# Where the scatters, the first half's sums and the shared expert's rows stand in a Mamba and mixture-of-experts kernel

**Profile.** How to read it: one execution, slowest core, us unless ns; L and a number is a source line. 1 busy time by engine, 2 the same in 40 slices (tenths; PEclk the granted TensorE clock), 3 DMA queues, 4 the chain that set the end, 5 groups by cost and what they waited for, 6 DMA issues and landing times.

```text
span 2556.5 us, 29182 instructions; the slowest of 8 cores (2527.8 to 2556.5 us)
## 1 busy us (share of the span) xinstructions
PE 1566.9 (61%) x7736; PEld 760.3 (30%) x7736; DVE 1915.2 (75%) x1558; ACT 1568.9 (61%) x2879; POOL 350.8 (14%) x302
## 2 busy tenths in 40 slices
PE   3634345454554645545746576756688867579995
PEld 1211111111122211112322233234354533246662
DVE  1397999998969999999899999989798973310003
ACT  5645666555669667567876786686577744234443
POOL 0000000000000400000013011002644410212220
PEclk9856677776677877667868888879899988789997
DMA  9499465567776554682313145233467735979975
GB/s 198 136 142 153 84 108 96 92 120 151 170 166 139 69 123 107 110 188 78 115 33 96 60 150 192 80 104 129 141 226 234 246 136 190 251 244 313 304 250 209
DMA packets 83119, 391.91 MB, mean 153 GB/s; under 512 B 21354, under 2 KB 30186, under 8 KB 55176
## 3 DMA queue, kind: packets, MB, share of 16 engines
q0 software_dynamic: 26272, 183.69, 33.8%
q1 hardware_dynamic: 56680, 206.28, 25.8%
HBM read 420.42 MB, written 123.64 MB: 213 GB/s over the span
## 4 chain that ended last, share of the span: by engine, by line
issue 31%; PE 23%; DMA 18%; DVE 14%; ACT 11%; POOL 1%; SPq 1%; DVEq 1%; ACTq 0%; POOLq 0%
PE ps_y L1637 6%; DVE abv L1155 5%; PE ps_c L1685 5%; PE ps_a L1666 4%; DVE hv L1144 4%; DMA scr_y<-ysc,sinfo 4%; PE ps_f L1547 3%; DMA xt<-x 3%; PE ps_f L1585 3%; ACT abv L1441 3%; DMA bcrep<-scr_bc 2%; DMA wr<-scr_out 2%; DMA scr_x<-xt 1%; DMA wa<-scr_e 1%; PE ps_f L1561 1%
## 5 line engine op out<-in xcount | busy, mean ns | idle before, releaser
L1144 DVE TENSOR_TENSOR_SCAN hv<-abv 128x2056 f16<-128x2056 f16 x256 | 1136.6, 4440 | 69.2 <-ACT abv L1441 51.1
L1441 ACT ACTIVATE abv<-ds,kc 128x512 f16<-128x512 f16 x1024 | 654.4, 711 | 69.6 <-DVE hv L1144 51.1
L1637 PE MATMUL ps_y<-abv,km 128*128 128x512 f16 x1024 | 359.5, 487 | 509.4 <-DVE abv L1155 509.1
L1134 DVE TENSOR_TENSOR abv<-ds,bcrep 128x2048 f16<-128x2048 f16 x256 | 309.3, 1208 | 34.8 <-DVE ds L1129 15.8
L1155 DVE TENSOR_TENSOR abv<-hv,bcrep 128x2048 f16<-128x2048 f16 x256 | 312.0, 1219 | 9.1 <-DMA bcrep<-scr_bc 9.1
L1637 PEld LDWEIGHTS ps_y<-abv,km 128*128 128x128 f16 x1024 | 103.5, 112 | 697.7 <-issue 654.4
L1547 PE MATMUL ps_f<-xlnT,wr 128*128 128x512 bf16 x896 | 253.8, 438 | 32.7 <-ACT zr L1323 15.0
L1029 DVE BATCH_NORM_STATS2 bst<-ps_f 128x6 f32<-128x512 f32 x6 | 4.2, 698 | 301.5 <-PE ps_f L1707 294.2
L1685 PE MATMUL ps_c<-wa,hT 128*128 128x512 bf16 x800 | 199.8, 403 | 45.1 <-DMA wa<-scr_e 25.8
L1407 ACT ACTIVATE hT<-ps_a,b 128x256 bf16<-128x256 f32 x304 | 126.0, 470 | 118.6 <-PE ps_a L1666 116.5
L1419 ACT ACTIVATE ysc<-ps_c,sinfo 128x512 bf16<-128x512 f32 x120 | 81.4, 686 | 123.5 <-PE ps_c L1685 69.1
(11 more groups left out here) (230 smaller groups left out, 1935.4 us busy)
## 6 DMA issues: line engine op xcount, KB each, us to landing
wa<-scr_e POOLq DMA_DIRECT2D x68, 1024.0 KB
scr_e<-e_w POOLq DMA_DIRECT2D x30, 2048.0 KB
wr<-scr_in SPq DMA_DIRECT2D x24, 1024.0 KB
bcrep<-scr_e SPq DMA_DIRECT2D x20, 1024.0 KB
bcrep<-scr_bc SPq DMA_DIRECT2D x32, 512.0 KB, 12.6
xt<-x SPq DMA_DIRECT2D x30, 512.0 KB, 6.0
wr<-scr_out SPq DMA_DIRECT2D x14, 1024.0 KB
wa<-scr_e SPq DMA_DIRECT2D x12, 1024.0 KB, 26.5
```

Source lines behind the costliest of these rows:

```text
L1134: v.tensor_mul(bv[:, step % 2, :, 2:T + 2], wdt[:, s_ % 2, :].unsqueeze(1).broadcast_to((128, 4, T)), brep[:, 4 * j:4 * j + 4, :]).then_in ...
L1144: v.tensor_tensor_scan(hv[:].rearrange("p n t -> p (n t)"), av[:, step % 2].rearrange("p n t -> p (n t)"), bv[:, step % 2].rearrange("p n ...
L1441: inst = s.activation(av[:, step % 2, n, 2:T + 2], dtv[:, s_ % 2, :], ACT.Exp, scale=k_a[:, g, 4 * j + n:4 * j + n + 1])
L1637: inst = t.matmul(YB[:], k_eyh, bv[:, step % 2, n, 2:T + 2], start=False, stop=(j == 3 and n == 3))
```

**Old kernel.**

| | before |
|---|---|
| time, median of 2 | 2561.6 us (2560.64 to 2562.55) |
| the profiled execution's time | 2558.11 us |
| its span, slowest core | 2556.5 us (the eight: 2527.8 to 2556.5) |
| VectorE busy | 1915.2 us (75%) |
| TensorE busy | 1566.9 us (61%) |
| ScalarE busy | 1568.9 us (61%) |
| GpSimd busy | 350.8 us (14%) |
| scatters (L914) | 86.0 us x48, GpSimd idle before them 45.0 us |
| mean granted TensorE clock, slowest core | 0.798 |

**Reference program.**

```python
x = x + _layernorm(_L0_attn_ref(_layernorm(x), ...))    # in_proj, conv, silu, scan over 16 states, out_proj
x = x + _layernorm(_L0_ffn_ref(_layernorm(x), ...))

def _L0_ffn_ref(x, router_W, router_b, sW1, sb1, sW2, sb2, eW1, eb1, eW2, eb2):
    shared = jax.nn.relu(xt @ sW1 + sb1) @ sW2 + sb2
    probs = jax.nn.softmax(xt @ router_W + router_b, axis=-1)     # 15 experts
    top_p, top_i = jax.lax.top_k(probs, 3)
    cw = jnp.zeros((n, E)).at[jnp.arange(n)[:, None], top_i].set(top_p)
    h = jax.nn.relu(jnp.einsum('nd,edh->neh', xt, eW1) + eb1)
    ye = jnp.einsum('neh,ehd->ned', h, eW2) + eb2
    return (shared + jnp.einsum('ned,ne->nd', ye, cw)).reshape(b, l, d)
```

**Change tried.** Four things are moved. All eight sums of the first half stand behind the shared units, where the first two stood before and in the midst of them; the waits and PSUM banks follow. The load of a buffer's second block comes 4 steps after the first block's sum and no longer 5. The twelve scatters of a quarter are put in four tasks of three, for each of the first three quarters in steps of their own (1 or 2 apart); the last quarter's four tasks stay in one step. For the second half's sums, the shared expert's row of each block is loaded by a task of its own (`sh`) after the last unit that uses the buffer, and the load behind the last unit (`cg`) takes the other three rows.

```diff
--- before.py
+++ after.py
@@ -148,8 +148,7 @@
 def comb_steps():
     out = {}
     for b in range(8):
-        out[(0, b)] = (LAST + 5 if b == 0 else UNITS[S14].at[("w2", 1, 1)] if b == 1
-                       else UNITS[E0].at[("mT", 0)] - 8 + b)
+        out[(0, b)] = UNITS[E0].at[("mT", 0)] - 8 + b
         out[(1, b)] = END1 + 5 + b
     return out
 
@@ -247,7 +246,8 @@
             p.put(p.pe, a + 3, "rank", q - 1)
             p.put(p.act, a + 4, "ev_rank", q - 1)
             p.put(p.dve, a + 5, "r_slot", q - 1)
-            p.put(p.pool, a + 5 + (q < NQ), "scatter", q - 1)
+            for b in range(4):
+                p.put(p.pool, a + 6 + b * (1 + q % 2) if q < NQ else a + 5, "scatter", q - 1, b)
     for h in range(2):
         n = LAST - 26 if h == 0 else UNITS[E0].at[("w2", 0, 0)]
         p.put(p.pe, n, "cwT", h)
@@ -272,9 +272,8 @@
                     p.put(p.pool, at, "load", i, m, piece)
     for (h, b), s in comb_steps().items():
         p.put(p.pe, s, "comb", h, b)
-        first = (h, b) == (0, 0)
         p.put(p.dve, s + 1, "st4", h, b)
-        p.put(p.act, s + 1 + first, "norm4", h, b)
+        p.put(p.act, s + 1, "norm4", h, b)
         p.put(p.dve, s + 3, "fin", h, b)
     return p
 
@@ -574,7 +573,7 @@
             return (wa[:, 0, :], wa[:, 1, :], w_xr, w_wr)[b // 2][:, (b % 2) * 4096:(b % 2 + 1) * 4096]
 
         def banks(h, b):
-            return ((CB, FB, AB) if h == 0 else (FB, CB, AB))[b % 3]
+            return (FB, CB, AB)[b % 3]
 
         def fbk(task):
             return FB[od.f[task] % 2]
@@ -750,6 +749,18 @@
                 blk = 8 * h + b
                 sy.dma_start(xc(h, b), scr_x2[blk * 128:(blk + 1) * 128, :]).then_inc(d_xc[b], 16)
 
+            def load_sh(b):
+
+                last = [i for i, u in enumerate(UNITS) if u.buf == (0 if b < 4 else 2)][-1]
+                if b // 2 % 2 == 0:
+                    sy.wait_ge(p_w1, 4 * last + 4)
+                else:
+                    sy.wait_ge(p_c, 4 * last + 4)
+                for rw in range(2):
+                    sy.wait_ge(d_ys[rw], 16 * (last + 1))
+                sy.dma_start(cg(1, b)[:, 3 * D:4 * D], scr_y[1].rearrange("(t k) n -> t k n", k=4)[128 * b:128 * (b + 1), 3, :]
+                             ).then_inc(d_xc[b], 16)
+
             def load_cg(h, b):
 
                 if h == 0:
@@ -764,7 +775,9 @@
                     sy.wait_ge(d_ys[rw], 16 * done)
                 if h == 1:
                     sy.wait_ge(p_c, 4 * done)
-                sy.dma_start(cg(h, b), scr_y[h].rearrange("(t k) n -> t (k n)", k=4)[128 * b:128 * (b + 1), :]
+                k = 4 if h == 0 else 3
+                sy.dma_start(cg(h, b)[:, 0:k * D],
+                             scr_y[h].rearrange("(t k) n -> t (k n)", k=4)[128 * b:128 * (b + 1), 0:k * D]
                              ).then_inc(d_xc[b], 16)
 
             def store_out(h, b):
@@ -876,12 +889,14 @@
                         store_cw(*task[1:])
                     elif task[0] == "xc":
                         load_xc(*task[1:])
+                    elif task[0] == "sh":
+                        load_sh(task[1])
                     elif task[0] == "cg":
                         load_cg(*task[1:])
                     elif task[0] == "out":
                         store_out(*task[1:])
             for b in range(8):
-                sy.wait_ge(d_xc[b], 96)
+                sy.wait_ge(d_xc[b], 112)
             slow_sp(sy)
 
 
@@ -904,16 +919,15 @@
                                      bass.IndirectOffsetOnAxis(sinfo[:, x.half, 2 * x.expert + a, 0:1], 0)
                                      ).then_inc(d_xg[a], 16)
 
-            def scatter(q):
-                h, b0 = q // 2, 4 * (q % 2)
+            def scatter(q, tb):
+                h, b = q // 2, 4 * (q % 2) + tb
                 if q == 0:
                     g.wait_ge(d_zi, 32)
                 g.wait_ge(v_slot, q + 1)
-                for b in range(b0, b0 + 4):
-                    for k in range(3):
-                        g.indirect_dma_start(scr_si[h], bass.IndirectOffsetOnAxis(sli[:, h, k, b:b + 1], 0),
-                                             info[:, k, b, :], None).then_inc(d_sc, 16)
-                if q % 2 == 1:
+                for k in range(3):
+                    g.indirect_dma_start(scr_si[h], bass.IndirectOffsetOnAxis(sli[:, h, k, b:b + 1], 0),
+                                         info[:, k, b, :], None).then_inc(d_sc, 16)
+                if b == 7:
                     g.wait_ge(d_sc, 24 * 16 * (h + 1))
                     g.dma_start(sinfo[:, h], scr_si[h][0:NRT * 128, :].rearrange("(t p) c -> p t c", p=128)
                                 ).then_inc(d_si, 16)
@@ -980,7 +994,7 @@
                     elif task[0] == "y":
                         store_y(*task[1:])
                     elif task[0] == "scatter":
-                        scatter(task[1])
+                        scatter(task[1], task[2])
 
 
         def dve_prog(v):
@@ -1282,7 +1296,7 @@
                 mv = mv4[:, n % 2, :]
                 s.wait_ge(v_s4, n + 1)
                 rstd(mv)
-                s.wait_ge(d_xc[b], 48 * h + 32)
+                s.wait_ge(d_xc[b], 32 if h == 0 else 96)
                 s.activation(xc(h, b), xc(h, b), ACT.Identity, bias=mv[:, 2:3]).then_inc(a_n4, 1)
 
             def ev_lnT(q, tb):
@@ -1675,8 +1689,6 @@
                     t.wait_ge(e_done(i, 1, dh), 16 * LOAD_IX[i])
                 if dh == 0 and rw == 0:
                     t.wait_ge(a_relu, 4 * i + 4)
-                    if i == S14:
-                        t.wait_ge(v_out, 1)
                 n = 4 * i + 2 * dh + rw
                 if n >= 2:
                     t.wait_ge(a_cev, n - 1)
@@ -1688,18 +1700,16 @@
 
             def comb(h, b):
                 ps = banks(h, b)
-
-                done = (S14 if b == 0 else E0) if h == 0 else len(UNITS)
+                done = E0 if h == 0 else len(UNITS)
                 if b >= 3:
                     t.wait_ge(v_out, 8 * h + b - 2)
-                if b < 3 or h == 0 and b == 3:
-                    if ps is CB:
-                        t.wait_ge(a_cev, 4 * done)
-                    elif ps is AB:
-                        t.wait_ge(a_relu, 4 * done)
-                    elif h == 0:
-                        t.wait_ge(a_fev, od.f[("x3T", NQ - 1, 3)] + 1)
-                t.wait_ge(d_xc[b], 48 * h + 32)
+                elif ps is CB:
+                    t.wait_ge(a_cev, 4 * done)
+                elif ps is AB:
+                    t.wait_ge(a_relu, 4 * done)
+                elif h == 0:
+                    t.wait_ge(a_fev, od.f[("x3T", NQ - 1, 3)] + 1)
+                t.wait_ge(d_xc[b], 32 if h == 0 else 96)
                 t.wait_ge(a_fev, od.f[("cwT", h)] + 1)
                 for dh in range(2):
                     for k in range(4):
@@ -1924,15 +1934,17 @@
                             at = UNITS[S14].at[("w1", 0)] + 4
                         put_moe(at, "load", i, m, piece)
         for h in range(2):
-            put_moe([s_ for s_ in plan.pool for t_ in plan.pool[s_] if t_ == ("scatter", 2 * h + 1)][0], "cw", h)
+            put_moe([s_ for s_ in plan.pool for t_ in plan.pool[s_] if t_ == ("scatter", 2 * h + 1, 0)][0], "cw", h)
         for tb in range(2, 4):
             put_moe(UNITS[S14].at[("w1", 0)] + tb - 1, "x3", NQ - 1, tb)
         last_z = [u for u in UNITS if u.buf == 3][-1]
         for (h, b), s_ in comb_steps().items():
-            soon = LAST + 2 if b < 2 else UNITS[S14].at[("w1", 0)] if b < 4 else comb_steps()[(h, b - 4)] + 5
+            soon = LAST + 2 if b < 2 else UNITS[S14].at[("w1", 0)] if b < 4 else comb_steps()[(h, b - 4)] + 4
             put_moe(soon if h == 0 else last_z.at[("w2", 1, 1)] + 2, "xc", h, b)
             put_moe(soon if h == 0 else END1 + 3, "cg", h, b)
             put_moe(s_ + 3, "out", h, b)
+            if h == 1:
+                put_moe([u for u in UNITS if u.buf == (0 if b < 4 else 2)][-1].at[("w2", 1, 1)] + 3, "sh", b)
         for step_ in MOE_AT:
             MOE_AT[step_].sort(key=lambda k_: k_[0] == "load")
 
```

**Predicted.** It took VectorE to bound the scans, TensorE's waits for first-half sum loads the stretch behind the shared units, and sums after the last store the tail; 10 + 12 + 1.5, about 24 us saved, gave 2538 us (2516 to 2556).

**Effect.** The edit saved 1.1% of the run time.

| | before | after |
|---|---|---|
| time, median of 2 | 2561.6 us (2560.64 to 2562.55) | 2532.92 us (2530.82 to 2535.02) |
| ratio, 95% interval | | 0.9887 (0.9845 to 0.9929) |
| the profiled execution's time | 2558.11 us | 2530.82 us |
| its span, slowest core | 2556.5 us (core 7) | 2529.1 us (core 2) |
| mean of the eight cores' spans | 2544.2 us | 2522.1 us |

The kernel is 28.7 us faster by its medians (2561.6 - 2532.92), and the mean core 22.1 us. The slowest core is not the same in the two traces, and the time to the 193rd scan differs by up to 21 us from core to core, so the stages are compared as means of all eight. The marks are read from each core's timeline: the 209th scan, the last scan, the first matmul of the last output projection, the end of the second shared unit, the first matmul of the first routed unit behind it, the end of the last unit, and the span's end.

What follows compares the result with a forecast made beforehand.

Steps and rivals of the forecast that it cites:

- Scatters, 10 us: In the scans' stretch, three scatters to a step hold GpSimd's queue a quarter as long; 10 us won, the rest returning as smaller waits.
- Sums, 12 us: Behind the shared units, first-half sums: about 8.4 us of load and 4 us of the store's wait go, 12 in all.
- where they cost the same: Two more sums, about 2.6 us each, become exposed behind the shared units but leave those units at the same cost.
- One serial round of loads gone, 12 us: Behind the shared units, one of two serial load rounds goes: about 8.4 us load plus 4 us of store wait.
- One step less between a sum and its buffer's reload: Behind the shared units, the seventh load no longer waits for the fifth block's output; the eighth still stands behind it.
- one round each for the fifth to eighth sums: Slower case: stores and reloads four deep behind the shared units; two more rounds of 21.8 us would give about 2595 us.
- Tail, 1.5 us: After the last store, the first sum's 6.64 us load keeps three quarters of its bytes there; 1.5 us saved.

**Why the prediction was right, and where its parts were off.**

The main cause of the measured gain is the move of the first half's sums: with it alone, the output projection and the shared units took 81.2 us instead of 91.9, and the stretch behind them 67.1 instead of 68.6, together 12.2 us. The scatters in threes gave 7.7 us when they were done alone, and the shared expert's rows loaded beside the last units 0.7 to 1.6. The forecast was 2538 us (2516 to 2556), by 10 us for the scatters, 12 for the sums and 1.5 for the tail; 2532.92 us was measured. In the traces of the whole change the three are 8.5, 12.7 and 1.6 us, and the mean core is 22.1 us faster. The ratio's interval (0.9845 to 0.9929) is 18 to 40 us, and 22.1 lies in it. The median of the slowest core moved by 28.7 us; no stretch accounts for the other 6.6, and no run shows their cause. The two parts tried alone had ratios of 0.9981 and 0.9963, and their product of 0.994 is 14 us, on the low side but with intervals that meet; by their mean cores they gave 3.6 and 14.8 us.

- **Scatters, 10 us: right.** The wait was read from one instruction, 14.12 us of VectorE for ScalarE for a store that stood behind twelve scatters. It fell to 1.43 us, and a smaller one came back (3.51 us on one core with the scatters alone). The queue was held for 9 us by the first three scatters, a third of the 27 before and not the quarter that was forecast. That the piece had to be broken up, and not only put elsewhere, was shown by the same twelve scatters put behind the store: the next unit's weight load then stood behind them, VectorE waited 14.04 us by way of it, and nothing was won (372.3 us against 370.2). That the two earlier quarters' scatters cost nothing is so in the trace before: on core 7 no wait of VectorE of over 1.5 us stands beside their 28 us each. The stretch to the 193rd scan moved by 0.5 us, in which a few us would not show.
- **Sums, 12 us: right in sum, wrong in place.** The step that failed is that the two early sums leave the shared units, "where they cost the same". Two sums are 5.2 us of TensorE there, and 10.9 us were won. The first sum's normalising also stood in ScalarE's queue ahead of the norms and copies that the shared units waited for; with that work alone put later the stretch fell by 4.3 us. The last 1.4 us are not shown; the candidate is the second sum's normalising, behind which TensorE waited 1.52 us on one core. By its own account the forecast had 5.2 us leave this stretch and 6.8 the next one; it was 10.9 and 1.8. That the sum of 12 came out is luck: what was won here beyond the sums' own time (5.7 us) made up for what the next step lacked (5.0).
- **One serial round of loads gone, 12 us: wrong.** The forecast took one of two reloads out of the path behind the shared units. A store and two reloads are still in it (8.23, 13.30 and 7.08 us in the chain, together 28.6, where 13.40, 8.39 and 7.49 made 29.3). The stretch fell by 1.8 us, or by 7.0 us if the 5.2 us of the two sums that came into it are counted. It varied by 3.9 us between runs with the same code, so neither is a sharp figure. What changed is in front of these three: on one core before, the store in the path stood in the sync queue behind a reload that waited for an earlier store, and left 8.5 us late; after, on another core, it left at once. That this is the gain of all eight isn't shown.
- **One step less between a sum and its buffer's reload: named, but its worth far too small.** The forecast had it only as the seventh load no longer waiting for the fifth block's output, a part of its 12 us. With the sums moved and the reloads left 5 steps behind, all four reloads ran one after the other, and the stretch behind the shared units took 94.4 us against 67.1. That is the mechanism that the forecast gave as its way to a slower kernel, "one round each for the fifth to eighth sums", and it was 4 steps that kept it out. A step of 3 did no better (70.6 us): the stores then ran one after the other.
- **Tail, 1.5 us: in keeping with it, at the edge of what shows.** A quarter of the bytes of the first load (6.64 us) was to go from behind the last store, which by bytes is 1.7 us and not 1.5. 50.9 us became 49.3, and the first load took 5.59 us instead of 6.31 on the same core. The kernels tried without this part had 50.0 to 50.9 us there, so 0.7 to 1.6 us is what can be said. VectorE's 3.2 us for each block bound the rest of the tail, as before.

On stores and reloads of one buffer the Trainium skill, "DMA: Bandwidth & Descriptors", section "Two DMAs through the same engine are not ordered", says that the completion semaphore is the order a kernel has. These reloads do wait on the semaphore of their buffer's store, and the traces show what that costs where the wait stands in one queue with other blocks' stores: with the reloads 3 steps behind, 15.1 us between a store's issue and the reload (2177.33 to 2192.44), with a finished block behind it.

**What to carry to other kernels.**

In a queue that is served in order, ask of each task that may wait what stands behind it: a long run of cheap descriptors (27 us here), a load that waits for a store, or work for something that nobody needs yet can each hold back what the critical engine needs. Work moved out of a stretch takes with it the waits that it caused in the other queues: here 5.2 us of TensorE took 10.9 us with it, 4.3 of them by the first sum's normalising. Where loads and stores of a ring of buffers share a queue, the distance between a sum and its buffer's reload decides what runs one at a time: too far and it is the reloads, too near and it is the stores. A wrong step can cost far more than it seems to (5, 4 and 3 steps gave 94.4, 67.1 and 70.6 us; the last two lie too close to tell apart). Write the queue's order down and follow each wait to the sum that it needs. Breaking a block into pieces helped (7.7 us) where moving it whole did not.

**What the runs showed of the hardware.**

**A scatter beside a scan.** An indirect DMA on GpSimd took 0.95 to 1.0 us by itself and 4 to 5 us when it began inside a scan of VectorE: in the kernel before, all 96 scatters of the eight cores that did took 4.03 to 4.96 us, and none of the other 288 more than 2.06. Timeline of the kernel before:

```profile
1791.24 4.43 DVE L1144 TENSOR_TENSOR_SCAN hv<-abv 128x2056 f16<-128x2056 f16 x1
1791.87 4.59 POOL L914 DMA_INDIRECT scr_si<-info,sli  x1 [0.27 <-issue]
1796.73 0.96 POOL L914 DMA_INDIRECT scr_si<-info,sli  x1 [0.27 <-issue]
```

It ended 0.79 us behind the scan (1796.46 and 1795.67), and the next one, under VectorE's `tensor_tensor`, took 0.96 us. The scatters took 98.3 us of GpSimd as a mean of the cores after the change and 90.3 before (104.4 and 86.0 are those of two different cores): 111 of them began inside a scan, and the others took longer too (up to 2.11 us). The stretch fell all the same. The Trainium skill, "SBUF — State Buffer", section "SBUF: two separate sides", says that VectorE can lock GpSimd out of a shared pair of ports, so that GpSimd can't write a DMA's descriptors, and names VectorE's 2-port modes as what does it. It names a second way as well, an operation with two inputs in SBUF against a GpSimd operation that reads SBUF. The blocking agrees with a lock held for the whole operation, with 4.59 us against 0.96. The section doesn't name the scan. A scan has two inputs in SBUF, but so has the `tensor_tensor` beside which the third scatter took 0.96 us, so which way the scan goes no run here shows.

**A sum behind a wait.** In the kernel before, the third block's sum, straight behind the shared units, took TensorE 2.6 us (from 2191.76), with a granted clock of 1.00. The sixth, for which TensorE had waited 10.79 us, took 4.75 us (from 2210.33), with a granted clock of 0.50 from 2210 to 2220 us (core 7). So a wait for a reload cost 2.1 us here beyond the wait itself.
